# Longer turns of first and second products in a mixture-of-experts stage

### What does this kernel compute?

```python
logits = xf @ gate_w + gate_b
probs = jax.nn.softmax(logits, axis=-1)
top2_vals, top2_idx = jax.lax.top_k(probs, 2)
cw = jnp.zeros((N, Ee)).at[jnp.arange(N)[:, None], top2_idx].add(top2_vals)
def step(acc, params):
    w1, bb1, w2, bb2, we = params
    h = jax.nn.gelu(xf @ w1 + bb1, approximate=False)
    y = h @ w2 + bb2
    return (acc + we[:, None] * y, None)
out, _ = jax.lax.scan(step, jnp.zeros_like(xf), (W1, b1, W2, b2, cw.T))
```

### What was edited?

Second products run in turns of eight, eight steps behind the first ones; the fold of a half batch is issued right behind the second products of the next one. The ring of activation tiles has ten tiles instead of eight. The four gate multiplies of a half batch, and the three adds on GpSimd, stand together in their engines' programs, at the step of the turn. The four PSUM banks of the first products, the two of the second products and the slots of the routing work are as before.

```diff
--- before.py
+++ after.py
@@ -39,7 +39,7 @@
 NG = B * NT // GT
 CWS = (NT - 1) * E + TALL
 QE = E // 2
-LAG, TURN = 6, 4
+LAG, TURN = 8, 8
 
 
 def at_least(eng, sem, value):
@@ -160,7 +160,7 @@
         qH, qL = ([qk_r[:, NP * (b + 2 * (b // 2) + low):NP * (b + 2 * (b // 2) + low) + NP] for b in range(B)]
                   for low in (0, 2))
         gb = [gb0, qk[:, 0:QE * NP].rearrange("p (q n) -> p q n", q=QE)]
-        RG = 8
+        RG = 10
         ge = ts_f[:, 0:RG * HALF].rearrange("p (k n) -> p k n", k=RG)
         yg = [t[:, 0:QE * HALF].rearrange("p (q n) -> p q n", q=QE)
               for t in (ts_f[:, RG * HALF:(RG + QE) * HALF], kbuf.ap().rearrange("p j n -> p (j n)"))]
@@ -398,12 +398,13 @@
                 ins = nc.gpsimd.tensor_tensor(yg[n % 2][:, 0, :], yg[n % 2][:, 0, :], yg[n % 2][:, q, :], ALU.add)
                 ins.then_inc(y_acc if q == QE - 1 else yg_chain, 1)
 
-            for k in range(S0 + KC + LAG + 2):
+            for k in range(S0 + KC + LAG + 1):
+                p = (k - S0 - LAG) // 2
+                if (k - S0 - LAG) % TURN == 0 and 0 <= p < KC // 2:
+                    for q in range(1, QE):
+                        gather(p + q)
                 for b, part in POOL_POST.get(k, ()):
                     post(b, part)
-                p = (k - S0 - LAG - 1) // 2
-                if (k - S0 - LAG) % 2 == 1 and 0 <= p < KC // 2 and p % QE:
-                    gather(p)
 
         @block.vector
         def _(dve):
@@ -771,17 +772,19 @@
                 y = ps[0:P, 6, 0:3 * C].rearrange("p (t c) -> p t c", c=C)
                 nc.vector.tensor_tensor(yo[:, b, tiles, :], y, h1[:, b, tiles, :], ALU.add).then_inc(y_sum, 1)
 
-            for k in range(KC + LAG + 2):
+            for k in range(KC + LAG + 1):
                 if k == 1:
                     attention_out(NG - 2)
                 if k == 4:
                     attention_out(NG - 1)
                 for b, part in DVE_POST.get(S0 + k, ()):
                     post(b, part)
-                if k >= LAG and k % 2 == 0 and k < KC + LAG:
-                    gated((k - LAG) // 2)
-                if k % E == E - 1 and k > E:
-                    y_down(k // E - 1)
+                if k >= LAG and (k - LAG) % TURN == 0:
+                    for p in range((k - LAG) // 2, (k - LAG + TURN) // 2):
+                        if p < KC // 2:
+                            gated(p)
+                    if k >= LAG + TURN:
+                        y_down((k - LAG) // TURN - 1)
 
         @block.scalar
         def _(act):
@@ -1262,11 +1265,11 @@
                     values_rows(NG - 1)
                 for b, step in PE_POST.get(S0 + k, ()):
                     post(b, step)
-                if k >= LAG and (k - LAG) % TURN == 0 and k < KC + LAG:
-                    for m in range(k - LAG, k - LAG + TURN):
+                if k >= LAG and (k - LAG) % TURN == 0:
+                    for m in range(k - LAG, min(k - LAG + TURN, KC)):
                         down(m)
-                if k % E == E - 1 and k > E:
-                    y_rows(k // E - 1)
+                    if k >= LAG + TURN:
+                        y_rows((k - LAG) // TURN - 1)
 
 
 # ---- launch: one core; inputs laid out as the program takes them ----
```

### What did one profiled run look like?

One profiled execution on the slowest core, in us unless ns is written; L12 is line 12 of the kernel. 1 busy time (PEld: TensorE's weight loads), 2 busy tenths in 40 slices (PEclk: granted clock), 3 DMA queues, 4 the chain that ended last, 5 costly groups with the idle time before them and its releaser, 6 DMA issues.

```text
span 231.7 us, 3542 instructions
## 1 busy us (share of the span) xinstructions
PE 197.3 (85%) x1192; PEld 126.9 (55%) x1192; DVE 132.9 (57%) x388; ACT 128.9 (56%) x246; POOL 55.6 (24%) x78
## 2 busy tenths in 40 slices
PE   6945869997689777999699969999977999999971
PEld 5512227986679655766567737653532455444431
DVE  3487872658876634446827973597494266234340
ACT  1364672236646386777546665566575567656430
POOL 3000000040460000005403420154844133234331
PEclk9999799999988999999979979999999999999997
DMA  4161290000000000000000004903900165067101
GB/s 141 21 137 17 44 215 3 0 3 0 1 3 0 0 0 0 3 0 1 3 0 0 4 2 87 184 3 72 201 0 0 40 153 116 21 143 144 33 0 33
DMA packets 16899, 10.58 MB, mean 46 GB/s; under 512 B 11188, under 2 KB 16500, under 8 KB 16882
## 3 DMA queue, kind: packets, MB, share of 16 engines
q1 hardware_dynamic: 16402, 10.34, 21.6%
q10 hardware_dynamic: 480, 0.03, 0.1%
HBM read 9.51 MB, written 0.86 MB: 45 GB/s over the span
## 4 chain that ended last, share of the span: by engine, by line
PE 55%; DVE 24%; issue 7%; ACT 7%; POOL 4%; DMA 2%; POOLq 0%; SPq 0%; DVEq 0%; ACTq 0%
PE ps L1231 11%; PE ps L1239 8%; PE ps L959 7%; PE ps L1151 5%; DVE ts L325 5%; PE ps L1164 4%; PE ps L1247 2%; PE ps L1055 2%; PE ps L1199 2%; PE ps L1058 2%; ACT ts L816 2%; PE ps L1003 2%; DVE st L530 2%; ACT xT L897 2%; DMA wk<-in_L_tok_W_key 2%
## 5 line engine op out<-in xcount | busy, mean ns | idle before, releaser
L949 ACT ACTIVATE ts<-ps,b1s 128x378 f32<-128x378 f32 x64 | 33.3, 576 | 27.6 <-PE ps L1231 27.5
L642 DVE CUSTOM_DVE_ANT_0 ts<-ps,hankel 126x742 f32<-126x742 f32 x24 | 22.2, 928 | 25.7 <-PE ps L959 25.7
L1231 PE MATMUL ps<-nS,w1s 64*128 64x378 f32 x128 | 35.6, 518 | 0.0
L897 ACT ACTIVATE xT<-ts,nmax 126x742 f32<-126x742 f32 x24 | 22.0, 915 | 15.3 <-DVE nmax L642 15.1
L1239 PE MATMUL ps<-ts,w2s 128*64 128x378 f32 x128 | 24.5, 496 | 2.4 <-DVE kbuf L762 1.2
L1151 PE MATMUL ps<-ident,xT 126*126 126x126 f32 x144 | 21.3, 287 | 4.6 <-ACT pT L905 3.8
L959 PE MATMUL ps<-kS,qk 128*126 128x372 f32 x96 | 23.3, 368 | 0.6 <-DVE vals L584 0.6
L1151 PEld LDWEIGHTS ps<-ident,xT 126*126 126x126 f32 x144 | 16.1, 146 | 13.1 <-ACT xT L897 6.9
L384 POOL TENSOR_TENSOR ln<-ln,half_neg 126x6 f32<-126x6 f32 x4 | 5.3, 1328 | 67.7 <-DVE ln L684 67.7
L1231 PEld LDWEIGHTS ps<-nS,w1s 64*128 64x128 f32 x128 | 14.0, 185 | 13.4 <-ACT ts L949 5.7
L905 ACT ACTIVATE pT<-ps 126x378 f32<-126x378 f32 x48 | 20.6, 479 | 1.1 <-PE ps L1151 0.9
(11 more groups left out here) (166 smaller groups left out, 345.7 us busy)
## 6 DMA issues: line engine op xcount, KB each, us to landing
gb<-gate_rows SPq DMA_DIRECT2D x8, 378.0 KB, 6.2
qk<-gate_rows SPq DMA_DIRECT2D x8, 378.0 KB, 6.5
xT<-in_x_columns SPq DMA_DIRECT2D x2, 375.0 KB, 3.5
hankel<-table_ext SPq DMA_DIRECT2D x1, 675.3 KB
xr<-in_x SPq DMA_DIRECT2D x4, 157.5 KB
out<-h SPq DMA_DIRECT2D x4, 157.5 KB
w1s<-in_L_ffn_W SPq DMA_DIRECT2D x2, 256.0 KB
w2s<-in_L_ffn_W SPq DMA_DIRECT2D x1, 256.0 KB
```

The source lines that it names most:

```text
L642: nc.vector.tensor_tensor_reduce(out=sc[:, i % 2, :].rearrange("p (h m) -> p h m", h=2), in0=s, in1=bias, scale=-1.0, scalar=BIG, op0=ALU. ...
L897: nc.scalar.activation(pr[:, i % 2, 0:NW], sc[:, i % 2, :], ACT.Exp, bias=nmax[:, i % 2:i % 2 + 1], scale=-1.0, accum_out=rsum[:, i:i + 1] ...
L949: nc.scalar.activation(ge[:, k % RG, :], ps[:, k % 4, 0:HALF], ACT.Gelu, bias=b1s[:, k % E:k % E + 1]).then_inc(gelu_done, 1)
L1231: mm(ps[:, k % 4, 0:HALF], w1s[rows, e, :], nS[rows, b, HALF * hf:HALF * hf + HALF], start=True, stop=True).then_inc(up_mm, 1)
```

### What were the times without the change?

| what | value |
|---|---|
| time, median of 2 runs | 237.6 us (236.23 to 238.96) |
| profiled execution: time, span | 234.35 us, 231.7 us |
| busy share of the span: TensorE, VectorE, ScalarE, GpSimd | 85%, 57%, 56%, 24% |
| TensorE busy, 205 to 215 us, granted clock | 10.00 of 10 us, 1.00 |
| first products (L1231), mean of one matmul | 518 ns |
| second products (L1239), mean of one matmul | 496 ns |
| six matmuls of a fold (L1247) in the chain | 0.80 us |
| GELU (L949), mean of one | 576 ns |

### What was predicted before the run?

TensorE was taken to set the pace in the expert stage. The terms summed as 237.6 + 2.0 (half batches) + 1.6 (routing blocks) + 0.4 (end) = 241.6 us; the forecast was 241.2 us, range 236.5 to 245.5.

### Did it help?

Change in run time: +4.0%.

The changed kernel takes 243.36 us (median of 11 runs, 239.9 to 247.34), the kernel before 234.95 us (median of 10 runs beside them and earlier, 230.91 to 238.96). The ratio is 1.040, with a 95% interval from 1.033 to 1.048: slower. Ratios and intervals compare only executions within 1.5% of the fastest of their kernel, so they can differ from the ratio of the medians over all, and of the profiled executions only the second one of the changed kernel lies above that. The profiled execution of the changed kernel took 243.42 us, its span is 240.9 us against 231.7.

A forecast was written before the change was run, and what follows sets the result against it.

The forecast's parts named there:

- the forecast side: Whole kernel: slower, forecast 241.2 us from 237.6; slower by over 2% had chance 0.36, faster by over 2% 0.10.
- the likeliest case: Whole kernel: a time within 2% of before, given a chance of 0.54.
- The step on the routing blocks: Expert stage, slots 16 and 32: gate multiplies stand behind VectorE's routing work, the third pair waits; +0.7 and +0.9 us.
- The first term: Slot 16 of the expert stage: the third pair waits for gate multiplies behind routing work, +0.7 us.
- The steady half batch: Expert stage: PSUM banks hold first and second products, a half batch takes 7.75 us, 0.34 more, six times: +2.0 us.
- the end counted as +0.4 us: Kernel end: three GpSimd adds and what follows stay on the path, starting about 0.4 us later after the last first product.
- The strongest way to the other side: First products hardly held by banks: pairing saves 0.83 us per half batch, 5.8 over seven, giving 232 us; no chance of its own.

### Why the forecast held for the time and not for its reasons

The measured time, 243.36 us, lies in the range of 236.5 to 245.5 us, and slower was the forecast side. But the likeliest case was a time within 2% of before, and the measured ratio is 1.040. That the time came so near is in part luck. The forecast added 3.6 us to the 237.6 us of two executions (its terms add up to 4.0 us, and no reason is given for the 0.4 us less); the kernel before has a median of 234.95 us over ten, and the two medians differ by 8.4 us. The sum was too small above all because the clock was not in it.

**The main cause.** While routing work is left, VectorE comes through its own program later than TensorE needs it, and turns of eight leave TensorE nothing else to do in the meantime. It waits, and then its granted clock is at half (0.50, the 1.2 GHz level) for microseconds. The part of the expert stage in which routing work is left was timed in each profile. In a profile of the changed kernel whose expert stage starts when that of the kernel before does (152.85 against 152.78 us), the part with the routing work takes 53.64 us instead of 43.62, 10.0 us more. The traces name 13.95 us of losses in it: waits of 1.93, 4.33 and 1.18 us, and half clock worth 2.86 us behind the first (7.24 us for what took 4.38 at full clock in the other profile of this kernel) and 3.65 us behind the second (8.70 us for what took 5.05 at full clock in a kernel that had useless matmuls put into the wait). The kernel before waits 2.4 us in this part (1.17, 0.25 and 0.97, leaving out small waits that both have), and stays at full clock. That makes 11.5 us; the 1.5 us that are missing to 10.0 probably came back by the longer rows of first products, which no run shows by itself. With turns of eight behind the routing work only, the kernel took 234.19 us (before 238.04, ratio 0.993 with an interval from 0.958 to 1.028) and this part 43.64 us; with turns of eight in this part only it took 243.15 us, and this part 53.55, with the same three waits. In the changed kernel's other profile the part took 49.32 us; its first wait was 0.56 us, with no half clock behind it, and the other two waits were the same within 0.01 us.

**The step on the routing blocks failed in its size.** It put +0.7 us for the gate multiplies that now stand behind the routing block at slot 16 and +0.9 us for those at slot 32. The places were right. The waits measured 4.32 and 1.18 us. The first term was mis-sized: VectorE's block ended at 178.15 us, when TensorE had stood still since 174.49. The Trainium skill ("TensorE: Matmul & The Clock Gate", section "Architectural detail: the array is 16× 32×32, not 1× 128×128") calls VectorE's queue strictly first in, first out; the trace agrees, for the last of the routing work, the normalised rows and the gate multiply start one behind the other, at 176.40, 176.53 and 178.06 us.

**The step that was missing is the clock.** The sum counted waits and work at full clock. With 4.5 us of useless matmuls put in the place of the 4.3 us wait, the part of the stage with the routing work took 45.59 us instead of 49.32, and the whole kernel 237.58 us. So half clock behind that one wait costs about 3.7 us, nearly as much as the wait.

**The other omission is the later first turn.** The change moves the first second products from step 6 to step 8. Before, four of them (158.08 to 159.50 us) filled the time in which VectorE wrote the rows that TensorE next transposes. Now it waits 1.93 us there, with half clock behind, in three of the six profiles of kernels with the first turn at step 8, and 0.56 to 0.58 us in the other three. That it is the later turn and not the longer one is shown by two kernels with the larger ring: with turns of four, but the first at step 8, the wait is there too, 1.93 us; with the first at step 6 it is not, and the part with the routing work takes 43.64 us. I read only the blocks around slots 12 to 16 and 28 to 32, and not those at the start of the stage.

**The steady half batch was right, and what was made of it wrong.** I forecast 7.75 us against 7.41: the four PSUM banks hold eight first products to 3.9 us, and the third pair of second products waits 0.20 us. Measured were 7.77 us, 3.86 us and 0.20 us. (The 3.77 us for eight first products before is right, but it is not three pairs and one alone, which would be 3.04 us; the rows give 1.46 us for three products, 1.47 for four and 0.83 for one.) The 0.34 us were then multiplied by six, +2.0 us, and the end counted as +0.4 us. In fact the part behind the routing work became 0.7 us shorter (34.57 against 35.30). In the changed kernel it has only two whole steady half batches (7.77 and 7.71 us), and up to the last first product four second products fewer are done there, 1.42 us of TensorE's time. The end did grow, from 9.55 to 9.94 us, as forecast. The step that failed is that half batches of two orders were compared, but not how much work each order had left behind the last first product.

**The strongest way to the other side** was that pairing saves 0.83 us per half batch. It did not: eight first products in a row took 3.86 us, not 2.94, at the GELUs' pace, eight in 3.84 us.

**One exchange of VectorE's order does not mend it.** With the gate multiplies put ahead of the routing work the kernel took 244.79 us: TensorE waited 2.98 and 3.18 us for the gates that it transposes instead, and fell to half clock both times. The two needs collide in the same block of VectorE's time. ScalarE stands close behind: with the wait for VectorE gone, eight matmuls of second products still took 2.64 us at full clock instead of 1.49, as their GELUs came late.

**What stays open.** Part of the spread is ahead of the expert stage. Eight profiles show it starting between 150.27 and 157.01 us, with the same instructions ahead of it. The granted clock differs there: from 10 to 20 and from 30 to 40 us it was 1.00 and 1.00 in the profile of the kernel before, whose stage starts at 152.78 us, and 0.85 and 0.80 in that of the changed kernel with the start at 157.01. No run tells why the clock falls there in one execution and not in another. What the early wait of 1.93 us and the half clock behind it cost was read from traces and not isolated by a kernel that removes only them. Whether another order of VectorE's program would keep most of the loss away was not tried.

### What carries over to other kernels?

Where an engine's instructions are grouped into longer turns, look at each wait that the short turns filled, above all where another engine has a block of its own work, and ask whether TensorE will stand still there. A wait of TensorE has two prices, its length and the half clock behind it; here they were 4.3 and 3.7 us. Waits of about 1 us had only the first in all places but one. Use the long turns where the other engines have slack, and count over the whole stage and its end, not over one period times their number.

### What did the runs show of the hardware?

The size of the second price was not expected. After the waits of 0.97 to 1.19 us in this stage the granted clock stayed at 1.00. After waits of 1.93, 2.91, 2.98, 3.18 and 4.33 us matmuls took nearly twice their time, and the granted clock was 0.50 in the windows that lie wholly in those stretches. They lasted 7.2 us behind the wait of 1.93 us and 8.7 us behind that of 4.33 in the second profile of the changed kernel, but over 16 us behind the same 1.93 us in the kernel with turns of four and the first turn at step 8. The length of the wait alone does not decide. In that kernel the clock also fell at about 180.1 us, 1.6 us after the end of a wait of 1.22 us (1.00 from 179 to 180 us, 0.50 from 180.5 to 183.5). And after 2.11 us without a matmul near the end, the last fold of the kernel before ran at full clock, six matmuls in 0.87 us. The Trainium skill ("TensorE: Matmul & The Clock Gate", section "What's actually happening") gives two levels of the clock, 1.2 and 2.4 GHz; the windows agree, with 0.50 and 1.00 and mixed values only where a window spans a change.

Matmuls whose results nobody reads paid for themselves: 38 instructions in 4.51 us, put where TensorE would have waited, took away the half clock behind, 3.7 us in the traces.

Two executions of one program can reach the same end by different ways: with the stage starting at 157.01 us the changed kernel's span was 240.9 us, and with 152.85 us it was 241.1.
